# Row sums of a softmax moved from TensorE to GpSimd in a fused attention and FFN layer

## The edit

The matrix of ones, `sums` on TensorE and the copy of bank 7 on VectorE go. GpSimd adds the 32 bf16 tiles of PT of a block into an f32 tile as they come, 31 additions of 128x512, each after the exponential of its tile. `ssum` gets a second buffer, and `sel` is 1 in place of 1/32. GpSimd's additions for block 0 stand ahead of the weight rounding in its program, those of blocks 1 to 3 behind it.

```diff
@@ gpsimd
+            def row_sums(n):
+                acc = ssum[n % 2][:]
+                if n >= 2:
+                    e.wait_ge(t_sr, n - 1)
+                for kb in range(1, NT):
+                    e.wait_ge(a_exp, NT * n + kb + 1)
+                    if kb >= 2:
+                        e.wait_ge(g_sum, (NT - 1) * n + kb - 1)
+                    first = PT[n % 2][:, 0:512] if kb == 1 else acc
+                    e.tensor_tensor(out=acc, in0=first, in1=PT[n % 2][:, 512 * kb:512 * kb + 512],
+                                    op=OP.add).then_inc(g_sum, 1)
+
+            row_sums(0)
             e.wait_ge(v_ws, 1)
             for j in range(DC):
...
+            for n in range(1, NB):
+                row_sums(n)
@@ vector
-            def row_sums(n):
-                e.wait_ge(t_sum, n + 1)
-                e.tensor_copy(out=ssum[:], in_=pb[7][:]).then_inc(v_ss, 1)
@@ scalar, exps
                 if n >= 2 and kb == 0:
                     e.wait_ge(t_pv, DC * (n - 1))
-                    e.wait_ge(t_sum, n - 1)
+                    e.wait_ge(g_sum, (NT - 1) * (n - 1))
@@ tensor
-            def sums(n):
-                if n == 0:
-                    e.wait_ge(v_s1, len(S1_ALL))
-                elif n < 3:
-                    e.wait_ge(v_rows, n + 2)
-                else:
-                    e.wait_ge(v_rinv, n)
-                for r in range(8):
-                    for q in range(4):
-                        last = e.matmul(pb[7][32 * q:32 * q + 32, :], ones32[:],
-                                        PT[n % 2][:, 512 * (4 * r + q):512 * (4 * r + q) + 512],
-                                        start=(r == 0), stop=(r == 7))
-                last.then_inc(t_sum, 1)
-
             def sum_rows(n):
-                e.wait_ge(v_ss, n + 1)
+                e.wait_ge(g_sum, (NT - 1) * (n + 1))
+                if n == 0:
+                    e.wait_ge(v_s1, len(S1_ALL))
+                else:
+                    e.wait_ge(v_rows, min(n + 2, NB))
+                    e.wait_ge(v_rinv, n)
                 for r in range(4):
-                    last = e.matmul(pb[7][:, r:r + 1], ssum[:, 128 * r:128 * r + 128], sel[:], start=True, stop=True)
+                    last = e.matmul(pb[7][:, r:r + 1], ssum[n % 2][:, 128 * r:128 * r + 128], sel[:], start=True, stop=True)
                 last.then_inc(t_sr, 1)
```

More of the change, by code:

```diff
@@ L127, in build_nc @@
         ident = sb("ident", [128, 128], BF16)
-        ones32 = sb("ones32", [128, 32], BF16)
         onesf = sb("onesf", [128, 128])
@@ L139, in build_nc @@
         HL = sb("HL", [128, 2 * NQ], BF16)
-        ssum = sb("ssum", [128, 512])
+        ssum = [sb(f"ssum{p}", [128, 512]) for p in range(2)]
         rinv = sb("rinv", [128, NQ])
@@ L180, in build_nc @@
         t_st, a_exp, t_pv, a_ot = sem("t_st"), sem("a_exp"), sem("t_pv"), sem("a_ot")
-        t_sum, v_ss, t_sr, v_rinv = sem("t_sum"), sem("v_ss"), sem("t_sr"), sem("v_rinv")
+        g_sum, t_sr, v_rinv = sem("g_sum"), sem("t_sr"), sem("v_rinv")
         a_wabs, v_wsum, t_wtot, v_ws, a_wq = (sem("a_wabs"), sem("v_wsum"), sem("t_wtot"), sem("v_ws"),
@@ L208, in _ @@
                     e.wait_ge(t_pv, 3 * DC)
-                    e.wait_ge(t_sum, 3)
+                    e.wait_ge(g_sum, 3 * (NT - 1))
                     for r in range(4):
@@ L225, in _ @@
                             base=0, pattern=[[-1, 128]], channel_multiplier=1).then_inc(g_init, 1)
-            e.memset(ones32[:], 1.0).then_inc(g_init, 1)
             e.memset(onesf[:], 1.0).then_inc(g_init, 1)
-            e.memset(sel[:], 1.0 / 32.0).then_inc(g_init, 1)
+            e.memset(sel[:], 1.0).then_inc(g_init, 1)
             e.memset(eps[:], 1e-5).then_inc(g_init, 1)
+            e.wait_ge(g_init, 5)
+            e.memset(xkT[64:66, :], 1.0).then_inc(g_init, 1)
             e.wait_ge(g_init, 6)
-            e.memset(xkT[64:66, :], 1.0).then_inc(g_init, 1)
-            e.wait_ge(g_init, 7)
             e.memset(xqT[64:66, :], 0.0).then_inc(g_init, 1)
@@ L443, in _ @@
                             negmax(3)
-                        if slot == 31:
-                            row_sums(0)
                     if k == WTOT_SLOT:
@@ L451, in _ @@
                         rows(n + 1)
-                    if n >= 1 and slot == 4:
-                        row_sums(n)
                     if k == LAST - 22:
@@ L497, in evict_kq @@
                           mul=1.0 / 32.0).then_inc(a_kq, 1)
-            e.wait_ge(g_init, 8)
+            e.wait_ge(g_init, 7)
             rstd_of(0)
@@ L672, in pv_half, with sum_rows @@
                     last.then_inc(t_pv, 1)
-            def sums(n):
+            def sum_rows(n):
+                e.wait_ge(g_sum, (NT - 1) * (n + 1))
                 if n == 0:
                     e.wait_ge(v_s1, len(S1_ALL))
-                elif n < 3:
-                    e.wait_ge(v_rows, n + 2)
                 else:
+                    e.wait_ge(v_rows, min(n + 2, NB))
                     e.wait_ge(v_rinv, n)
-                for r in range(8):
-                    for q in range(4):
-                        last = e.matmul(pb[7][32 * q:32 * q + 32, :], ones32[:],
-                                        PT[n % 2][:, 512 * (4 * r + q):512 * (4 * r + q) + 512],
-                                        start=(r == 0), stop=(r == 7))
-                last.then_inc(t_sum, 1)
-            def sum_rows(n):
-                e.wait_ge(v_ss, n + 1)
                 for r in range(4):
-                    last = e.matmul(pb[7][:, r:r + 1], ssum[:, 128 * r:128 * r + 128], sel[:], start=True, stop=True)
+                    last = e.matmul(pb[7][:, r:r + 1], ssum[n % 2][:, 128 * r:128 * r + 128], sel[:], start=True, stop=True)
                 last.then_inc(t_sr, 1)
@@ L775, in _ @@
                             e.wait_ge(v_rows, 2)
-                        if slot == 31:
-                            sums(0)
                     if k == WTOT_SLOT:
@@ L784, in _ @@
                         rows(n + 1)
-                    if n >= 1 and slot == 4:
-                        sums(n)
                     if k == LAST - 22:
```

## The program it belongs to

```python
def attn(x, Q, K, VO):                       # x: (4, 4096, 1024), already normalised
    xq = einsum('btd,rd->btr', x, Q)         # rank 64
    xk = einsum('bue,re->bur', x, K)
    scores = einsum('btr,bur->btu', xq, xk) / sqrt(1024)
    return einsum('btu,bue->bte', softmax(scores, axis=2), x @ VO)

def ffn(x, weight):                          # x already normalised
    w_scale = mean(abs(weight)) + 1e-8
    w_quant = clip(round(weight / w_scale), -1, 1)
    a_scale = max(abs(x), axis=-1) + 1e-8
    a_quant = round(clip(x / a_scale * 127, -128, 127))
    return einsum('bsi,oi->bso', a_quant, w_quant) * (w_scale * a_scale / 127)

x = x + attn(layernorm(x), Q, K, VO)
x = x + ffn(layernorm(x), weight)
```

## Where the time went without the edit

| what | us |
|---|---|
| median of 3 runs | 526.28 (526.23 to 529.12) |
| the profiled execution: its time, and the span of its slowest core | 527.38, 524.7 |
| spans of the 8 cores | 518.7 to 524.7 |
| TensorE matmuls busy | 459.9 (88% of the span) |
| VectorE, ScalarE, GpSimd busy | 263.2, 198.0, 87.8 (50%, 38%, 17%) |
| share of TensorE in the chain that ended last | 75% |
| one pass of the weight rounding on GpSimd, 128x1024 f32: L244, L247 | 1.116, 1.039 |

### Its profile

The page is one execution under the profiler, slowest core; times in us unless marked ns, Lnnn a source line. Parts: engine busy times, 40 slices in busy tenths (PEclk is TensorE's granted clock), DMA queues, the critical chain, the costliest instruction groups (busy, mean ns, idle before and its releaser), DMA issues.

```text
span 524.7 us, 8336 instructions; the slowest of 8 cores (518.7 to 524.7 us)
## 1 busy us (share of the span) xinstructions
PE 459.9 (88%) x2674; PEld 241.2 (46%) x2674; DVE 263.2 (50%) x502; ACT 198.0 (38%) x337; POOL 87.8 (17%) x48
## 2 busy tenths in 40 slices
PE   0277667799899999999999999999999999999925
PEld 0244333244344444444444444444476766676512
DVE  3777984476787834260533434260524633566252
ACT  0688994367535561423233233323221011110140
POOL 5997891000182000000000000000000000000010
PEclk9987898699999999999999999999999999999968
DMA  8987798700000000002012020202111622100101
GB/s 225 326 243 242 214 294 181 143 2 1 0 2 2 0 1 1 1 1 81 40 41 80 1 81 2 81 1 80 41 41 41 200 81 81 41 22 22 40 40 80
DMA packets 11592, 40.64 MB, mean 77 GB/s; under 512 B 1184, under 2 KB 1184, under 8 KB 11552
## 3 DMA queue, kind: packets, MB, share of 16 engines
q1 hardware_dynamic: 10368, 37.75, 21.9%
q0 software_dynamic: 1184, 2.36, 3.1%
HBM read 34.08 MB, written 8.39 MB: 81 GB/s over the span
## 4 chain that ended last, share of the span: by engine, by line
PE 75%; DMA 6%; DVE 6%; issue 6%; ACT 4%; SPq 1%; DVEq 0%; POOL 0%; ACTq 0%; POOLq 0%
PE pb L658 32%; PE pb L736 10%; PE pb L712 9%; PE pb L669 6%; PE pb L650 6%; DMA hx<-xb 5%; PE pb L631 4%; PE pb L622 3%; PE pb L613 2%; ACT PT L489 2%; DMA y<-hx 2%; PE pb L725 1%; PE pb L683 1%; DVE pmax L286 1%; SPq L194 1%
## 5 line engine op out<-in xcount | busy, mean ns | idle before, releaser
L658 PE MATMUL pb<-PT,xn 128*128 128x512 bf16 x768 | 195.7, 381 | 1.7 <-DVE xqT L302 0.9
L521 ACT ACTIVATE PT<-pb 128x512 bf16<-128x512 f32 x128 | 74.3, 598 | 143.2 <-PE pb L650 143.2
L658 PEld LDWEIGHTS pb<-PT,xn 128*128 128x128 bf16 x768 | 74.6, 98 | 92.7 <-issue 11.0
L286 DVE TENSOR_REDUCE pmax<-pb 128x1 f32<-128x512 f32 x128 | 85.5, 688 | 31.6 <-PE pb L631 31.5
L358 DVE SCALAR_TENSOR_TENSOR hx<-pb,rinv,hx 128x512 f32<-128x512 f32 x24 | 16.9, 746 | 105.6 <-PE pb L712 81.8
L253 POOL TENSOR_SCALAR PT<-PT,tst 128x1024 f32<-128x1024 f32 x2 | 2.2, 1118 | 343.8 <-DVE tst L418 343.8
L669 PE MATMUL pb<-PT,xn 128*128 128x256 bf16 x512 | 59.2, 273 | 0.0
L712 PE MATMUL pb<-VOc,OT 128*128 128x512 bf16 x256 | 57.7, 379 | 0.0
L613 PE MATMUL pb<-ident,xn 128*128 128x128 bf16 x256 | 23.6, 250 | 36.7 <-ACT xn L481 18.1
L669 PEld LDWEIGHTS pb<-PT,xn 128*128 128x128 bf16 x512 | 49.8, 98 | 8.4
L631 PE MATMUL pb<-xkT,xqT 66*128 66x512 bf16 x128 | 49.5, 390 | 1.7 <-ACT xqT L496 0.9
(11 more groups left out here) (84 smaller groups left out, 345.1 us busy)
## 6 DMA issues: line engine op xcount, KB each, us to landing
PT<-xb SPq DMA_DIRECT2D x30, 512.0 KB, 7.0
hx<-xb SPq DMA_DIRECT2D x18, 512.0 KB, 4.5
y<-hx SPq DMA_DIRECT2D x12, 512.0 KB, 2.7
PT<-wt SPq DMA_DIRECT2D x8, 512.0 KB, 4.9
VOc<-vo POOLq DMA_DIRECT2D x1, 2048.0 KB, 22.8
y<-PT SPq DMA_DIRECT2D x4, 512.0 KB, 2.6
KQT<-kq POOLq DMA_DIRECT2D x1, 256.0 KB, 8.4
```

What stands on the lines that cost most here:

```text
L286: e.reduce_max(out=pmax[:, NG * t + j:NG * t + j + 1], in_=pb[S1_BANK[s]][:], axis=AX).then_inc(v_s1, 1)
L521: e.activation(out=PT[n % 2][:, 512 * kb:512 * kb + 512], in_=pb[2 + kb % 2][:], func=AF.Exp).then_inc(a_exp, 1)
L658: last = e.matmul(pb[c % 2][:], xn[:, 1024 * kb + 128 * c:1024 * kb + 128 * c + 128], PT[n % 2][:, 512 * kb:512 * kb + 512], start=(kb == ...
```

## Expected

TensorE was taken to bound the kernel from about 97 to 480 us; removing four calls, 4 x 1.84 = 7.4 us, gave 526.3 - 7.4 = 518.9 us. The prediction was 519.3 us, range 516.5 to 538.

## Timing with the edit

The kernel now needs 1.4% less time.

The kernel after the change takes 520.26 us (median of 4 runs, 518.83 to 521.26), the kernel before, in the runs beside it, 527.70 us. The ratio is 0.9855, with a 95% interval of 0.9826 to 0.9884: 1.45% faster, some 7.6 us. The profiled execution took 521.26 us; its cores span 511.0 to 517.9 us, where those of before spanned 518.7 to 524.7.

A forecast was written before the change was run, and what follows sets the result against it.

The forecast's parts named there:

- Four calls of 1.84 us lie on the chain, so 7.4 us go.: TensorE, about 97 to 480 us: four calls of 32 products on the chain leave, 4 x 1.84 = 7.4 us.
- The 518.9 us of the sum: Whole kernel: 526.3 - 7.4 = 518.9 us, if GpSimd's additions never hold anyone up.
- The last call's share passes to the end too, through an FFN product and the steps behind it.: Last block: the last call stands ahead of an FFN product that stores, loads and VectorE steps follow; its 1.84 us passes.
- With the first call goes the short wait for the copy of the bank.: TensorE, first call of sums: its removal also removes the short wait for the copy of the bank; no size given.
- Block 0 has 50 us for 31 additions, 1.62 us each; beyond that the time goes up by what is missing.: GpSimd ahead of the weight rounding: 149.7 - 2.3 - 97.2 = 50 us of room; about 1.3 us per addition was expected.
- the 137 that was worked out: GpSimd, block 0: additions start near 97.2 us and, at about 1.3 us each with the wait, end at 137 us.
- If reading bf16 costs as much as the passes that write it, an addition takes 1.9 us or more, and the kernel becomes slower.: GpSimd additions: bf16-writing passes take 3.78 us for 1024; at that rate an addition takes 1.9 us or more.
- The strongest way to a slower kernel: Block 0: additions at about 2.05 us end at 161 us, weights 14 us late, about 533 us; slower by over 1%: 0.30.
- VectorE's chain has slack in the later blocks.: Blocks after block 0: some 90 us for 31 additions on GpSimd, and slack in VectorE's chain.

## Looking back

### Why the prediction was right

The main cause of the outcome: the products with ones occupied TensorE, which bounds the middle of the kernel, for 1.84 us in each of four calls, and their removal passed whole to the end. With the products put back alone, read by nobody, and GpSimd's additions kept, the kernel took 527.75 us, 1.0002 times the kernel before (0.9979 to 1.0025); without them it took 520.26 us, 0.9855 times (0.9826 to 0.9884).

- "Four calls of 1.84 us lie on the chain, so 7.4 us go." Right. From the first group of summing matmuls to the last, with three calls between them, all eight cores took 221.5 us with the calls and 215.6 or 215.7 us without, 1.9 us a call, and the median time fell by 7.4 us (527.70 to 520.26). The 518.9 us of the sum lies 1.4 us below the measured time because it was counted from 526.28 us, and the kernel before came to 527.70 us with one more run. The difference held because TensorE was busy without a break on both sides of each call; the products were back to back work, not filler for a wait.
- "The last call's share passes to the end too, through an FFN product and the steps behind it." Right: on the one core that is compared in both kernels, the lead grew from 5.7 to 7.7 us over that call, and its span was 7.4 us shorter at the end.
- "With the first call goes the short wait for the copy of the bank." Wrong, though no size hung on it. With the products back and the copy still gone, TensorE took the same 0.54 us for the two score products and 1.73 us for the eight products between the first call and the summing matmuls as in the kernel before. The copy held up nobody.
- "Block 0 has 50 us for 31 additions, 1.62 us each; beyond that the time goes up by what is missing." Right on the room, right on the price in part by luck. An addition took 1.153 us, and 1.29 us from one start to the next, the 1.3 us that was estimated from an f32 pass with one input; that two inputs of 512 cost what one of 1024 does was a guess that no row had shown. The additions ended at 141.2 us instead of the 137 that was worked out, mostly because on the profiled core they started 2.9 us later, and GpSimd then waited 2.8 us more for VectorE. Four additions more changed nothing (520.09 us). With 24 more ScalarE waited 23.3 us for the weights and the kernel took 544.49 us, 24.2 us more, nearly what was missing. But that is a near balance of two things that the prediction left out: TensorE stood still for 20.7 us only, and lost by estimate 3.4 us more because it resumed at a granted clock of 0.50. The Trainium skill (GPSIMD Engine Reference, 3.1 Elementwise — side-by-side cycle accounting) has 4497 ns for an f32 addition of 2048 elements, an estimate of 1.12 us for 512; the trace agrees with 1.153.
- "If reading bf16 costs as much as the passes that write it, an addition takes 1.9 us or more, and the kernel becomes slower." The condition did not hold, and the reading behind it was wrong. All additions read bf16 tiles and took 1.15 us. The row taken as the bound, 3.78 us for a pass of 1024 elements into bf16, is slow for its form: the same subtraction and multiplication by two columns took 2.15 us for 512 elements with f32 on both sides, while a multiplication and addition by a column and a constant wrote bf16 in 0.69 us. The strongest way to a slower kernel that the prediction named rested on this.
- "VectorE's chain has slack in the later blocks." Right, and it was needed: VectorE's passes over the rows took 4.2 us more from 196 to 385 us, because some of them had to wait for an addition of GpSimd to end, but VectorE also waited some 76 us for TensorE there. The end did not move: with products and additions together the kernel took 1.0002 times the time of the kernel before.

### What to carry to other kernels

Work that the bounding engine does back to back was worth its full time here when it moved to an engine that idled, and the sum could be read off the chain; what has to be checked is the receiver's program order, since an engine that works in order delays what stands behind the new work. Work out the room there (here 50 us for 31 additions, ahead of the weight rounding) and divide. When a row is borrowed as a price, take one of the same form: the type of its output was not what made the borrowed one slow.

### What the runs showed of the hardware

- Some of VectorE's passes over 128x1024 f32 waited for GpSimd's additions. In the kernel after, 56 passes of the eight cores started while an addition was running (48 of the subtraction and 8 of the conversion to bf16), and all of them ended 0.54 to 0.56 us after that addition did; the other 280 of the three kinds of pass took 0.75 or 0.76 us, the conversion 0.69 or 0.70, as in the kernel before. The subtraction's mean went so from 753 to 1183 ns. The multiplication and addition on the centred rows stayed at 753 ns, and none of its 112 passes started during an addition. The additions on the slowest core took 1142 to 1180 ns, so they lost 0.03 us at most. The Trainium skill (SBUF — State Buffer, Who interferes with whom) lets a VectorE pass in a 2-port mode and a GpSimd instruction use a shared pair of ports one at a time, the one that issues first going first; the trace agrees in which passes wait and until when, but that these passes run in such a mode no run here shows.
- After TensorE's pause of 20.7 us, in the run with 24 more additions, it was granted 0.50 of its clock, the 1.2 GHz level, from 160 to 180 us, though it had resumed at 175.84 us, then 0.87 to 190 us and 1.00 after that. By estimate this cost 3.4 us beside the pause itself.
- On GpSimd an addition of two tiles of 128x512 took 1.15 us whether it read f32 and bf16 or bf16 alone, and whether it wrote f32 or bf16, while a subtract-and-multiply by two columns took 2.15 us where a multiply-and-add by a column and a constant took 0.69 us.
